# Copying each gathered block's scores at once, in place of a pause between gathers

## The chip, the cores and the metric

The kernel runs on one core of a Trainium2 chip. The core has five engines with a queue each: TensorE (matmul; its weight loads are listed apart as PEld), VectorE (DVE), ScalarE (ACT), GpSimd (POOL) and SyncE (SP), and 16 DMA engines that they share. The metric is the device time of one execution in microseconds (us).

## The reference

Four graph layers over 3,125 nodes of 128 features and 50,000 edges follow one another, each on `relu(layernorm(x))` and each added to `x`. The change touches the fourth, an attention layer with four heads, which runs twice, once with each end of the edges as receiver:

```python
def _attention_aggregate(h_proj, sender, receiver, attn_vec, num_nodes):
    h_sender = h_proj[sender]
    h_receiver = h_proj[receiver]
    e = einsum('ehd,hd->eh', h_sender, attn_vec[:, :HD]) + einsum('ehd,hd->eh', h_receiver, attn_vec[:, HD:])
    e = leaky_relu(e, NEG_SLOPE)
    e_max = segment_max(e, receiver)
    alpha = exp(e - e_max[receiver])
    alpha_sum = segment_sum(alpha, receiver)
    alpha = alpha / (alpha_sum[receiver] + EPS_SOFTMAX)
    return segment_sum(h_sender * alpha[..., None], receiver)
...
h_in = _attention_aggregate(h_proj, src, dst, a_in, n)
h_out = _attention_aggregate(h_proj, dst, src, a_out, n)
```

## The kernel before

The edges have been sorted by receiver tile in earlier layers. For the attention layer they lie in chunks of 128 edge slots: 416 chunks for the first direction (d=0) and 448 for the second (d=1). The bound of chunks is fixed, 50,000 edges do not fill them, and what is left over at the end of each direction is padding. Eight chunks (`GROUP`) are a group, so there are 52 and 56 groups, 108 in all, numbered through by n; two groups are a slot of the top pass, four a lap of the later ones.

**The table.** For each direction SP writes a table `T_att` to device memory: for every node its 128 projected features and 12 more numbers, the sender's scores of four heads in three bf16 parts each (`ROW_ATT` = 140 numbers, 560 bytes).

**The stream on GpSimd (`stream_pool`).** `gather(n)` issues eight indirect DMAs, one per chunk, each bringing 128 rows of the table by the indices in `idx` into a block of `ring1`; `ring1` has three buffers of a group each. Each of the eight raises `landed1` of its buffer by 16 when it has landed. Behind each gather stands a pause: a `nop` that raises the semaphore `paused`, and a wait for that value. `keep(n)` waits until all eight gathers of the group have landed and then copies the 12 score columns of the eight blocks (128 partitions x 8 x 12) as bf16 to `sE`, which raises `scores_here` by one. The order on GpSimd's queue is gather(0), gather(1), keep(0), gather(2), keep(1) and so on over both directions without a break. From the fourth group on, a gather first waits until SP has stored the buffer's former contents (`spilled1`) and until their scores are copied (`scores_here`).

**SP (`spill_sp`)** stores every landed group to `spill` in device memory; ScalarE later loads it back from there, in the weighted pass.

**The top pass (`top_act`, `top_pe`, `top_dve`)** follows the stream a group at a time. ScalarE's `bring` waits for `scores_here` >= n + 1 and copies the group's scores into `score_buf` (L1068), VectorE writes the receiver's digits beside them (L1127, L1131), TensorE transposes them (`turn`, L1095), ScalarE takes the result out of PSUM (`take`, L1074), TensorE spreads the scores over receivers with masks (`mask`, L1106, four units a group), and VectorE takes the maximum over the edges (L1139, one reduction a unit). `turn` for the next half stands ahead of `mask` for the present one.

After the top pass of a direction come, for the same direction, `guard` (maxima per receiver, exponentials; L1160 to L1275) and `weighted` (the weighted sums; L1330 to L1413), and only then the top pass of d=1. GpSimd has no work in guard and weighted, so its stream goes on into d=1's chunks meanwhile; their scores go to `W`, those of d=0 to `h`.

GpSimd also issues the 400 scatters of an earlier sort (L1470), one behind another with no pause between them, and at the very start of the program a memset and a plain DMA that waits for it (L1460, L1461). `pool_link` makes an operation raise a semaphore and the next one wait for it.

Of the kernel before, what the change touches and what calls it, by code (L numbers as in the profile page):

```python
# [15 lines left out]
N_NODES, N_EDGES, D = 3125, 50000, 128  # L16
# [6 lines left out]
GROUP = 8  # L23
# [21 lines left out]
GB = (0, GR[0])  # L45
# [12 lines left out]
RING1 = 3  # L58
# [42 lines left out]
def gnn_kernel(nc, edges, x_in, consts, steps, weights, bias_cols, bias_rows, attn, out):  # L101
    with ExitStack() as ctx:
# [3 lines left out]
        def sem(name):  # L106
            return ctx.enter_context(nc.semaphore(name))
# [53 lines left out]
        def view(at, width, rows=P):  # L161
            return arena[0:rows, at:at + width]
# [55 lines left out]
        ring1 = view(24128, RING1 * GROUP * ROW_ATT).rearrange("p (b j f) -> p b j f", b=RING1, j=GROUP)  # L218
# [9 lines left out]
        def pairs(at, d):  # L228
# [15 lines left out]
        sE = [a[:, 0:SPLIT * e // 2].bitcast(BF16).rearrange("p (k c) -> p k c", c=SPLIT * HEADS)  # L244
              for a, e in ((h[:, :, :].rearrange("p t f -> p (t f)"), EDGE[0]), (W, EDGE[1]))]
# [47 lines left out]
        src_spread, src_turned, src_read = sem("src_spread"), sem("src_turned"), sem("src_read")  # L293

        table = {n: sem(f"table_{n}") for n in ("att0", "att1")}
        digits_ready, paused = sem("digits_ready"), sem("paused")
        round_done = sem("round_done")
        scatters_begun = sem("scatters_begun")

# [23 lines left out]
        scores_here, scores_brought = sem("scores_here"), sem("scores_brought")  # L323
        landed1 = [sem(f"landed1_{b}") for b in range(RING1)]
# [731 lines left out]
                    elu_dve(v, 8 + 6 * i + 4 + X + 1, X, "fc2", agg2T[:, :, cols(i, X)], ("res2", 4 * i + 2 + X + 1))  # L1056


        QUAD = 4
        UNITS = 2 * GROUP // QUAD  # L1060

        def top_act(a, d):

            def bring(i, half):
                n = GB[d] + 2 * i + half
                a.wait_ge(scores_here, n + 1)
                a.wait_ge(sT_summed, n + 1)
                a.copy(score_buf[:, half, :, 0:SPLIT * HEADS], sE[d][:, bass.ds(i * SLOTS + half * GROUP, GROUP), :]) \  # L1068
                    .then_inc(scores_brought, 1)

            def take(i, half):
                a.wait_ge(sT_summed, 2 + GB[d] + 2 * i + half + 1)
                bank = PS[0:SIGNS, (4 + 2 * half) * BANK:(5 + 2 * half) * BANK].bitcast(BF16)
                a.copy(sT[0:SIGNS, half * GROUP:(half + 1) * GROUP, :],  # L1074
                       bank.rearrange("p (j e) -> p j e", j=GROUP)).then_inc(sT_ready, 1)

            bring(0, 0)
            with a.Fori(0, ST[d] - 1) as i:
                bring(i, 1)
                take(i, 0)  # L1080
                bring(i + 1, 0)
                take(i, 1)
            bring(ST[d] - 1, 1)
            take(ST[d] - 1, 0)
            take(ST[d] - 1, 1)

        def top_pe(t, d):
# [10 lines left out]
            def mask(i, half):  # L1098
# [3 lines left out]
                for q in range(UNITS):  # L1102
                    s = half * GROUP + q // 2 * QUAD
                    t.wait_ge(reduced, n * UNITS + q + 1)
                    for hd in range(q % 2 * 2, q % 2 * 2 + 2):
                        last = t.matmul(PS[:, hd * BANK:(hd + 1) * BANK], pick[:, hd, :],  # L1106
                                        sT[:, s:s + QUAD, :].rearrange("p j e -> p (j e)"), start=True, stop=True)
                    last.then_inc(masked_ready, 1)
# [13 lines left out]
        def top_dve(v, d):  # L1122
# [12 lines left out]
            def reduce(i, half, units):  # L1135
                for q in units:
                    v.wait_ge(masked_ready, (2 * (SB[d] + i) + half) * UNITS + q + 1)
                    u = q % 2 * 2
                    v.tensor_reduce(cmax[d][:, u:u + 2, bass.ds(i * SLOTS + half * GROUP + q // 2 * QUAD, QUAD)],  # L1139
                                    PS[:, u * BANK:(u + 2) * BANK].rearrange("p (h k e) -> p h k e", h=2, k=QUAD),  # L1140
                                    AX_X, ALU.max).then_inc(reduced, 1)
# [138 lines left out]
        ALL_GROUPS = sum(GR)  # L1280

        def stream_pool(p):

            def gather(n):
                d, b = int(n >= GR[0]), n % RING1
                if n == 0:
                    p.wait_ge(order0_ready, 1)
                    for name in ("att0", "att1"):  # L1290
                        p.wait_ge(table[name], 32)
                if n >= RING1:
                    p.wait_ge(spilled1[b], 16 * (n // RING1))
                    p.wait_ge(scores_here, n - RING1 + 1)
                for j in range(GROUP):
                    k = (n - GB[d]) * GROUP + j
                    p.indirect_dma_start(out=ring1[:, b, j, :], out_offset=None, in_=T_att[d][:, :],  # L1297
                                         in_offset=bass.IndirectOffsetOnAxis(ap=idx[:, d, k:k + 1], axis=0)) \
                        .then_inc(landed1[b], 16)
                    p.nop().then_inc(paused, 1)  # L1300
                    p.wait_ge(paused, n * GROUP + j + 1)

            def keep(n):
                d, b = int(n >= GR[0]), n % RING1
                g = (n - GB[d]) * GROUP
                p.wait_ge(landed1[b], 16 * GROUP * (n // RING1 + 1))
                p.tensor_copy(sE[d][:, g:g + GROUP, :], ring1[:, b, :, D:]).then_inc(scores_here, 1)

            for n in range(ALL_GROUPS):
                gather(n)  # L1310
                if n:
                    keep(n - 1)
            keep(ALL_GROUPS - 1)

        def spill_sp(sp):
            with sp.Fori(0, ALL_GROUPS // RING1) as i:
# [137 lines left out]
        @block.gpsimd  # L1454
        def _(p):
            p.memset(x[:, TILES - 1, :], 0.0).then_inc(x_cleared, 1)
            p.memset(zeros[:, :], 0.0)
            p.memset(eps[:, :], 1e-5).then_inc(zeros_ready, 1)
            pads = view(28800, CH[0]).bitcast(I32)
            pool_link(p.memset(pads, 0))  # L1460
            p.dma_start(order0.rearrange("(p k) o -> p (k o)", p=P), pads).then_inc(pads_written, 16)  # L1461
            p.wait_ge(loaded_x, 16 * TILES)
            first_norm(p)
            p.wait_ge(placed, 1)
            first_split(p)
            count_pool(p)
            p.wait_ge(addr_ready, 1)
            p.sem_inc(scatters_begun)
            for j in range(EC):
                p.indirect_dma_start(out=order0[:, :], out_offset=bass.IndirectOffsetOnAxis(ap=addr[:, j:j + 1], axis=0),  # L1470
                                     in_=packed[:, j:j + 1], in_offset=None).then_inc(scattered, 16)
            p.wait_ge(scattered, 16 * EC)
            p.wait_ge(score_summed, 1)
            pool_link(p.memset(sT, 0.0))
            p.wait_ge(self_summed, 1)
            stream_pool(p)
# [355 lines left out]
```

## Time and profile before

| | |
|---|---|
| median of 3 runs | 3343.69 us (3343.07 to 3347.37) |
| the profiled execution | 3345.7 us |
| its span in the profile | 3343.9 us |
| VectorE busy | 2277.9 us (68%) |
| TensorE busy | 2195.4 us (66%) |
| GpSimd busy | 1651.9 us (49%) |
| ScalarE busy | 834.7 us (25%) |
| granted TensorE clock, mean | 0.826 |

The profile is one execution. The profiled execution's time is that of the whole run, the span runs from its first to its last recorded instruction; times within the trace count from the span's start. Sequencer work (semaphores, registers) is not counted as busy; where it is shown it bears a q behind the engine's name (POOLq). "Idle before" is the time an engine stood still ahead of an instruction, and the releaser named behind it is inferred from the semaphores.

### The profile page before, as it was taken

What the parts mean: (1) busy time and instruction counts of PE and PEld (TensorE: products, weight loads), DVE (VectorE), ACT (ScalarE), POOL (GpSimd) and SP (SyncE); (2) the same over time, 40 slices, a digit from 0 to 9 for tenths busy, and PEclk for the clock granted to TensorE, in tenths of its full rate; (3) what the DMA queues carried; (4) which work ended last, traced back from release to release, by engine and by line L of the source; (5) the groups of instructions that cost most, each with busy time, mean ns of one, the idle gap of its engine ahead of it and who ended that gap; (6) DMA issues with size and microseconds to landing.
All of it is one profiled execution on the core that took longest, in us unless ns stands there. A gap on an engine that the chain in (4) does not pass through costs nothing.

```text
span 3343.9 us, 47335 instructions
## 1 busy us (share of the span) xinstructions
PE 2195.4 (66%) x12658; PEld 1289.2 (39%) x12659; DVE 2277.9 (68%) x3122; ACT 834.7 (25%) x1389; POOL 1651.9 (49%) x1455
## 2 busy tenths in 40 slices
PE   0488877787895989995863544444466656648562
PEld 0233455454452445553443111111366621118562
DVE  8999888888558730055232454444987699999777
ACT  0099432332001020022100111111254422216341
POOL 7400133333048777778203777777877777700000
PEclk9799999999997999997886565555559989975897
DMA  2000011111442524400634433335348833520452
GB/s 71 0 0 0 28 46 39 44 44 39 147 138 80 168 56 100 90 6 1 146 71 80 115 115 112 112 113 107 96 142 280 265 110 111 100 31 0 152 178 74
DMA packets 195121, 301.57 MB, mean 90 GB/s; under 512 B 120540, under 2 KB 133818, under 8 KB 194922
## 3 DMA queue, kind: packets, MB, share of 16 engines
q1 hardware_dynamic: 138986, 175.88, 16.6%
q0 software_dynamic: 40512, 62.87, 10.5%
q10 hardware_dynamic: 15552, 61.94, 6.0%
q8 instruction: 36, 0.59, 0.1%
q14 instruction: 35, 0.29, 0.0%
HBM read 191.65 MB, written 88.01 MB: 84 GB/s over the span
## 4 chain that ended last, share of the span: by engine, by line
PE 40%; DVE 25%; issue 17%; POOL 5%; ACT 5%; DMA 4%; DVEq 1%; ACTq 1%; SPq 0%; POOLq 0%; PEldq 0%
PE PS L537 15%; PE PS L698 9%; PE PS L883 6%; POOL arena L1297 5%; DVE arena L1139 5%; ACT arena L513 4%; DVE arena L558 4%; DMA arena<-T_att,idx 3%; PE PS L972 3%; DVE arena L1195 3%; PE PS L475 2%; PE PS L959 1%; DVE arena L373 1%; PE PS L1106 1%; PE PS L1241 1%
## 5 line engine op out<-in xcount | busy, mean ns | idle before, releaser
L1297 POOL DMA_INDIRECT arena<-T_att,idx x864 | 843.8, 977 | 285.1 <-issue 126.9
L537 PE MATMUL PS<-arena 128*128 128x400 f16 (+2 forms) x4320 | 779.4, 331 | 275.4 <-issue 117.1
L537 PEld LDWEIGHTS PS<-arena 128*128 128x128 f16 (+2 forms) x4320 | 526.4, 157 | 519.4 <-issue 356.7
L1139 DVE TENSOR_REDUCE arena<-PS 128x1024 f32 (+1 forms) x432 | 502.4, 1213 | 303.1 <-PE PS L1106 302.9
L1470 POOL DMA_INDIRECT order<-arena x400 | 512.9, 1282 | 249.5 <-issue 249.5
L558 DVE TENSOR_SCALAR arena<-arena 128x1600 f16<-128x1600 f16 x448 | 386.4, 906 | 63.8 <-PE PS L537 59.6
L1106 PE MATMUL PS<-arena,pick 128*128 128x512 bf16 x864 | 333.8, 490 | 142.4 <-DVE arena L1139 137.9
L698 PE MATMUL PS<-arena 128*128 128x512 f16 (+1 forms) x1575 | 317.0, 360 | 95.4 <-issue 82.1
L632 POOL TENSOR_TENSOR rdeg<-rdeg,arena 128x1600 f32<-128x1600 f32 x48 | 159.5, 3323 | 314.0 <-ACT arena L616 314.0
L1095 PE MATMUL PS<-ident_b,score_buf 128*32 128x128 bf16 x864 | 89.2, 266 | 283.9 <-ACT score_buf L1068 274.5
L698 PEld LDWEIGHTS PS<-arena 128*128 128x128 bf16 x1575 | 147.6, 99 | 260.8 <-issue 108.7
L513 ACT ACTIVATE arena<-arena 125x128 f16<-125x128 f16 x600 | 186.1, 388 | 77.3 <-DVE arena L492 71.8
L1106 PEld LDWEIGHTS PS<-arena,pick 128*128 128x128 bf16 x864 | 61.2, 107 | 366.1 <-DVE arena L1139 323.8
L1095 PEld LDWEIGHTS PS<-ident_b,score_buf 128*32 128x32 bf16 x864 | 65.9, 118 | 349.4 <-issue 277.1
L1344 DVE TENSOR_TENSOR arena<-PS,key 128x1024 f32<-128x1024 f32 x108 | 132.3, 1225 | 89.5 <-PE PS L537 85.4
L1241 PE MATMUL PS<-ident_b,arena 128*128 128x128 bf16 x864 | 111.1, 309 | 89.0 <-issue 68.0
L616 ACT CAST arena<-PS 128x1600 f16<-128x1600 f32 x50 | 74.6, 1492 | 346.0 <-PE PS L537 346.0
L1074 ACT COPY arena<-PS 32x1024 bf16<-32x1024 bf16 x108 | 107.9, 999 | 208.7 <-PE PS L1095 208.7
L883 PE MATMUL PS<-arena 128*128 128x400 f16 x800 | 147.0, 337 | 10.8 <-DVE arena L860 8.8
L487 DVE TENSOR_SCALAR arena<-arena 125x448 f16<-125x448 f16 x400 | 152.7, 383 | 0.0
L972 PE MATMUL PS<-arena,W 128*128 (+1 forms) x384 | 136.3, 514 | 21.1 <-DVE arena L1002 10.4
L1273 ACT COPY arena<-PS 128x1024 bf16<-128x1024 bf16 x108 | 109.3, 1012 | 161.3 <-PE PS L1241 160.9
(258 smaller groups left out, 2681.5 us busy)
## 6 DMA issues: line engine op xcount, KB each, us to landing
spill<-arena SPq DMA_DIRECT2D x108, 560.0 KB, 3.0
arena<-spill ACTq DMA_DIRECT2D x108, 560.0 KB, 4.0
arena<-A SPq DMA_DIRECT2D x50, 800.0 KB, 4.5
A<-arena SPq DMA_DIRECT2D x50, 400.0 KB, 2.4
arena<-A SPq DMA_DIRECT2D x50, 400.0 KB, 3.3
arena<-T_att,idx POOLq DMA_INDIRECT x864
order<-arena POOLq DMA_INDIRECT x400
T_att<-h SPq DMA_DIRECT2D x2, 1600.0 KB, 13.3
```

What stands on the lines that cost most here:

```text
L513: last = a.activation(B0[:, g, j, k, :], eq0[:, g, j, :], ACT.Copy, scale=sort_v[:, 2 + k, c])
L537: return t.matmul(where, lhsT, rhs, start=False, stop=True, skip_group_check=True)
L558: v.tensor_scalar(oh_d[s], steps_h, dst_in[:, bass.ds(RING_D * i + s, 1)], None, ALU.is_equal) \
L632: p.tensor_tensor(at, at, stage[c % RING_A], ALU.add).then_inc(cell_counted, 1)
L698: last = t.matmul(PS[:, a0:a1], narrow[s][:, k, :], strips[g % RING][:, a0:a1], start=(k == 0 and s == 0), stop=(k == TILES - 1 and s == S ...
L883: last = t.matmul(PS[:, at:at + w], wide[c][s][:, k, :], halves[n % HALVES][:, q * w:(q + 1) * w], start=(k == 0 and s == 0), stop=(k == T ...
L972: last = t.matmul(o, wt(name, c * H1 + ob * P), rhs, start=(n == 0), stop=(n == len(terms) - 1))
L1095: last = t.transpose(bank[:, j * P:(j + 1) * P], score_buf[:, half, j, :], ident_b[:, :])
L1106: last = t.matmul(PS[:, hd * BANK:(hd + 1) * BANK], pick[:, hd, :], sT[:, s:s + QUAD, :].rearrange("p j e -> p (j e)"), start=True, stop=True)
L1139: v.tensor_reduce(cmax[d][:, u:u + 2, bass.ds(i * SLOTS + half * GROUP + q // 2 * QUAD, QUAD)], PS[:, u * BANK:(u + 2) * BANK].rearrange(" ...
L1297: p.indirect_dma_start(out=ring1[:, b, j, :], out_offset=None, in_=T_att[d][:, :], in_offset=bass.IndirectOffsetOnAxis(ap=idx[:, d, k:k + ...
L1470: p.indirect_dma_start(out=order0[:, :], out_offset=bass.IndirectOffsetOnAxis(ap=addr[:, j:j + 1], axis=0), in_=packed[:, j:j + 1], in_off ...
```

## The change

`KEEPS` is 8 (= `GROUP`), so a part is one chunk. The pause behind each gather is gone. In its place the copy of the group before is cut into eight: behind gather j of group n comes the copy of block j of group n - 1 (128 partitions x 12), and GpSimd then waits until that copy has raised `scores_here`, which now counts copies and not groups. The wait for all eight landings of group n - 1 stands ahead of the first of the eight copies, that is, behind the first gather of group n. The waits for the buffer stand ahead of the group's first gather, as before. Behind the last group follow its eight copies. ScalarE's `bring` waits for the eighth copy of its group.

```diff
-        digits_ready, paused = sem("digits_ready"), sem("paused")
+        digits_ready = sem("digits_ready")
...
+        KEEPS = GROUP
...
             def bring(i, half):
                 n = GB[d] + 2 * i + half
-                a.wait_ge(scores_here, n + 1)
+                a.wait_ge(scores_here, KEEPS * n + KEEPS)
...
-            def gather(n):
+            def gather(n, part):
                 d, b = int(n >= GR[0]), n % RING1
-                if n == 0:
+                if n == 0 and part == 0:
                     p.wait_ge(order0_ready, 1)
                     for name in ("att0", "att1"):
                         p.wait_ge(table[name], 32)
-                if n >= RING1:
+                if n >= RING1 and part == 0:
                     p.wait_ge(spilled1[b], 16 * (n // RING1))
-                    p.wait_ge(scores_here, n - RING1 + 1)
-                for j in range(GROUP):
+                    p.wait_ge(scores_here, KEEPS * (n - RING1 + 1))
+                for j in range(part * GROUP // KEEPS, (part + 1) * GROUP // KEEPS):
                     k = (n - GB[d]) * GROUP + j
                     p.indirect_dma_start(out=ring1[:, b, j, :], out_offset=None, in_=T_att[d][:, :],
                                          in_offset=bass.IndirectOffsetOnAxis(ap=idx[:, d, k:k + 1], axis=0)) \
                         .then_inc(landed1[b], 16)
-                    p.nop().then_inc(paused, 1)
-                    p.wait_ge(paused, n * GROUP + j + 1)
-
-            def keep(n):
+
+            def keep(n, part):
                 d, b = int(n >= GR[0]), n % RING1
-                g = (n - GB[d]) * GROUP
-                p.wait_ge(landed1[b], 16 * GROUP * (n // RING1 + 1))
-                p.tensor_copy(sE[d][:, g:g + GROUP, :], ring1[:, b, :, D:]).then_inc(scores_here, 1)
+                g = (n - GB[d]) * GROUP + part * GROUP // KEEPS
+                w = GROUP // KEEPS
+                if part == 0:
+                    p.wait_ge(landed1[b], 16 * GROUP * (n // RING1 + 1))
+                p.tensor_copy(sE[d][:, g:g + w, :], ring1[:, b, part * w:(part + 1) * w, D:]).then_inc(scores_here, 1)
+                p.wait_ge(scores_here, KEEPS * n + part + 1)
 
             for n in range(ALL_GROUPS):
-                gather(n)
-                if n:
-                    keep(n - 1)
-            keep(ALL_GROUPS - 1)
+                for part in range(KEEPS):
+                    gather(n, part)
+                    if n:
+                        keep(n - 1, part)
+            for part in range(KEEPS):
+                keep(ALL_GROUPS - 1, part)
```

## Rows read from the trace of the kernel before

**Rows 1.** The page: engines, shares of the ending chain, SP's spill stores (landing last).

```profile
PE 2195.4 (66%) x12658; PEld 1289.2 (39%) x12659; DVE 2277.9 (68%) x3122; ACT 834.7 (25%) x1389; POOL 1651.9 (49%) x1455
...
PE PS L537 15%; PE PS L698 9%; PE PS L883 6%; POOL arena L1297 5%; DVE arena L1139 5%; ACT arena L513 4%; DVE arena L558 4%; DMA arena<-T_att,idx 3%; PE PS L972 3%; DVE arena L1195 3%; PE PS L475 2%; PE PS L959 1%; DVE arena L373 1%; PE PS L1106 1%; PE PS L1241 1%
...
spill<-arena SPq DMA_DIRECT2D x108, 560.0 KB, 3.0
```

**Rows 2.** Waits of ScalarE, 1808 to 2358: total us, times, longest.

```profile
ACT score_buf L1068 <- POOL h L1307: 527.5, 52, 68.9
```

**Rows 3.** GpSimd's instructions on `arena`: ns min/median/max, first and last start; idle until.

```profile
L1297 POOL DMA_INDIRECT arena<-T_att,idx x864: 938/944/5282, 1808.4 to 2931.4; - x173
...
L1307 POOL CAST W<-arena x56: 262/276/1919, 2356.6 to 2948.7; 128x96 bf16<-128x96 f32 x56
L1307 POOL CAST h<-arena x52: 270/275/282, 1828.1 to 2345.7; 128x96 bf16<-128x96 f32 x52
...
  POOLq L1300: 96.8, 315
```

**Rows 4.** Timeline of GpSimd, 2008 to 2013: start us, us, instruction, idle before.

```profile
2008.56 0.94 POOL L1297 DMA_INDIRECT arena<-T_att,idx  x1 [0.30 <-issue]
2009.80 0.94 POOL L1297 DMA_INDIRECT arena<-T_att,idx  x1 [0.30 <-issue]
2010.75 0.27 POOL L1307 CAST h<-arena 128x96 bf16<-128x96 f32 x1
2011.18 0.96 POOL L1297 DMA_INDIRECT arena<-T_att,idx  x1 [0.17 <-issue]
```

**Rows 5.** Busy time of each engine in d=1's top pass.

```profile
core 0: us, PE busy (x) PEld busy (x) DVE busy (x) ACT busy (x) POOL busy (x), PEclk, DMA share, GB/s
...
2684.00:2930.00 246.00, 152.03 (x804) 46.54 (x804) 242.12 (x300) 59.74 (x102) 190.94 (x216) 0.97 0.46 105
```

**Rows 6.** Waits of VectorE, 2690 to 2964.

```profile
DVE arena L1139 <- PE PS L1106: 3.6, 2, 3.2
```

**Rows 7.** Timeline of GpSimd, the end of the stream.

```profile
2931.41 1.08 POOL L1297 DMA_INDIRECT arena<-T_att,idx  x1 [0.30 <-issue]
2935.15 0.26 POOL L1307 CAST W<-arena 128x96 bf16<-128x96 f32 x1 [2.65 <-DMA arena<-T_att,idx]
2948.66 0.27 POOL L1307 CAST W<-arena 128x96 bf16<-128x96 f32 x1 [13.25 <-DMA arena<-T_att,idx]
```

**Rows 8.** Timeline of all engines, the end of d=1's top pass.

```profile
2948.96 0.27 ACT L1068 COPY score_buf<-W 128x96 bf16<-128x96 bf16 x1 [5.55 <-POOL W L1307]
...
2951.02 11.64 DVE L1139 TENSOR_REDUCE arena<-PS 128x1024 f32 x10
...
2951.39 0.62 PE L1095 MATMUL PS<-ident_b,score_buf 128*32 128x128 bf16 x8
```

**Rows 9.** The chain that ended last, end of d=0's top pass.

```profile
2348.33 9.14 DVE arena L1139 x8
```

**Rows 10.** The pauses' instructions on GpSimd's sequencer.

```profile
L1300 POOLq EVENT_SEMAPHORE  x864: 17/17/17, 1808.1 to 2925.5; - x173
```

**Rows 11.** Timeline of GpSimd, scatters of the sort.

```profile
1204.68 1.19 POOL L1470 DMA_INDIRECT order<-arena  x1 [0.30 <-issue]
1206.17 1.18 POOL L1470 DMA_INDIRECT order<-arena  x1 [0.30 <-issue]
```

**Rows 12.** Timeline of GpSimd, linked operations on whole tiles.

```profile
147.95 6.30 POOL L942 TENSOR_TENSOR rdeg<-h,arena 128x3200 f32<-128x3200 f32 x1
154.31 2.92 POOL L943 CAST arena<-rdeg 128x3200 bf16<-128x3200 f32 x1
```

**Rows 13.** Timeline of GpSimd, the first microseconds.

```profile
1.35 0.10 POOL L1458 MEMSET eps<- 128x2 f32 x1
1.38 0.45 POOL L1460 MEMSET arena<- 128x416 int32 x1
2.14 0.75 POOL L1461 DMA_DIRECT2D order<-arena  x1 [0.32 <-POOL arena L1460]
```

**Rows 14.** The chain that ended last, at the stream's start.

```profile
1790.96 16.59 DMA T_att<-parts
...
1807.61 0.53 issue
1808.14 0.02 POOLq L1300
1808.15 0.21 issue
1808.36 0.33 POOL arena L1297
```

**Rows 15.** The chain that ended last, one group's landing.

```profile
1999.67 2.54 DMA arena<-T_att,idx
...
2002.23 0.02 POOLq L1306
2002.25 0.07 issue
2002.32 0.04 POOL arena L1297
```

**Rows 16.** Busy time and DMA share by stretch; columns as in group 5.

```profile
1850.00:2336.00 486.00, 227.50 (x763) 69.00 (x760) 237.14 (x288) 55.22 (x95) 375.68 (x432) 0.54 0.41 113
...
2480.00:2680.00 200.00, 125.27 (x1255) 117.87 (x1255) 141.88 (x129) 78.74 (x108) 156.15 (x172) 0.92 0.81 259
...
2900.00:2920.00 20.00, 12.38 (x66) 3.72 (x66) 20.00 (x26) 4.70 (x8) 15.43 (x18) 1.00 0.92 68
2920.00:2935.00 15.00, 9.16 (x49) 2.70 (x48) 15.00 (x19) 3.52 (x6) 9.85 (x11) 1.00 1.05 81
2935.00:2948.00 13.00, 8.27 (x46) 2.58 (x46) 13.00 (x18) 2.17 (x3) 0.26 (x1) 1.00 0.89 40
```

**Rows 17.** DMA issues, 2480 to 2680: KB each, us to landing.

```profile
spill<-arena SPq DMA_DIRECT2D x19, 560.0 KB, 4.2
```

**Rows 18.** Timeline of GpSimd during d=0's guard.

```profile
2382.70 5.28 POOL L1297 DMA_INDIRECT arena<-T_att,idx  x1 [0.30 <-POOLq L1300]
```

## The prediction

> **What bounds the kernel now.** I read the page first. The chain that ended last passes through GpSimd's gathers and VectorE's max reductions [rows 1]; neither share says which stage would move, so I went by stage. The change lies in the gather stream of the fourth layer, which has two directions, d=0 and d=1.
>
> In the top pass of d=0, ScalarE's copy of the scores (L1068) waits 527.5 us for GpSimd's copy L1307 [rows 2]. The 52 copies of d=0 run from 1828.1 to 2345.7, one per group of eight gathers [rows 3]: 517.6/51 = 10.15 us a group. In it (timeline) a gather is 0.94 long, 0.30 idle, start to start 1.25; the copy begins with no idle after the eighth gather and the next gather 0.17 after the copy [rows 4]. So GpSimd itself is the bound there, end to end; 7 x 1.25 + 1.38 is the 10.15.
>
> In the top pass of d=1 it looks different. GpSimd had run ahead while VectorE did the rest of d=0, and VectorE is busy 242.1 of 246 us; its reductions wait only 3.6 us in all [rows 5, 6]. But the stream finishes barely in time. The last copy starts at 2948.66 [rows 7], ScalarE brings it by 2949.23 and TensorE turns it at 2951.39, when its queue comes to it; VectorE reduces without a gap until 2962.66 [rows 8]. So the stream has 2.2 us to spare (2951.39 - 2949.23). A stream later than that is late for the end of the kernel, and an early one gains in d=1 only what d=0 gained. Where the stream is the bound, its end costs 11.7 us from the last copy's start (2345.7) to the last of the eight reductions behind it, 2357.5, as in d=0 [rows 3, 9]; d=1 now has 14.0 there, so 2.3 of a delay vanish, the same slack seen from the other end. The eight are two groups: the transposes of the last slot's second half stand ahead of the masks of its first.
>
> **What the change removes.** 864 pauses: a nop that raises `paused` and a wait for it. The nop takes 17 ns of GpSimd's sequencer, and the last one ran at 2925.5, 5.9 us before the last gather began at 2931.4 [rows 3, 10]: the sequencer is several gathers ahead of the engine, so pauses lie under the running gathers. The 0.30 idle is the engine's own: the scatters L1470, with no pause between them, have the same 0.30 [rows 11]. I price the removal at nothing. 107 whole copies of 0.27 us go too; each lengthened its gather's step from 1.25 to 1.38, which is in the 10.15.
>
> **What it adds.** 864 copies of one row block each (128x12), and after each a wait until that copy is done, ahead of the next gather. For each gather:
> - gather: 0.96, as after a copy now [rows 4].
> - copy: not in the trace. The 128x96 one is 0.276 [rows 3], a 128x3200 cast of the same types 2.92 [rows 12]: 0.85 ns an element, so 84 fewer elements are 0.07 less, 0.20. Below it lies the smallest GpSimd operation at all, a memset of two elements, 0.10 [rows 13]; above, the present 0.28. I take 0.20, since casts show the larger fixed part.
> - copy's end to the next gather's start, now with a wait: not in the trace for a gather. Lower bound: 0.17, without a wait [rows 4]. Upper bound: a gather released with nothing queued; the table landed at 1807.55 and the gather began at 1808.36, 0.81 [rows 14]. Nearest row: the one GpSimd DMA that waits for the operation ahead of it, L1461, starts 0.32 after the memset [rows 13]. I take 0.30.
>
> The step is 0.96 + 0.20 + 0.30 = 1.46 against 1.25, so eight are 11.68.
>
> The 0.81 contains 0.53 between the wait's record and the first pause's record [rows 14], the sequencer's own time on one gather. It is hidden if the sequencer works on the waiting gather while the engine still runs, and added if the wait holds the sequencer. L1461's 0.32 leaves no room for 0.53 after the wait, but it is a plain DMA; no row of before shows a gather that waits for the operation ahead. The Trainium skill, Perfetto Trace Analysis, section "DMA Instruction — SWDGE (GPSIMD)", has it that a DMA from GpSimd is decoded and pushed first and then waits for its semaphore in a queue behind the sequencer; by that rule the 0.53 is hidden and the sum is the one below, by its opposite the second rival's.
>
> A second count goes by starts alone: 1.38 (gather, copy, gather) less 0.07 for the smaller copy plus the 0.06 of a linked step (from 147.95 + 6.30 to 154.31 [rows 12]) is 1.37, eight are 10.96 and with a landing wait of 0.32 (below) 11.3; 103 x 1.13 + 25 - 2 = 139 (terms below), 3483 us. It gives the lower end of the forecast's own range; for the value I stay with the DMA's row, since what follows the link there is a DMA. The same page of the Trainium skill, section "GPSIMD Engine Instruction", advises to time GpSimd by start-to-start spacing and not by reported durations; that would speak for 3483.
>
> **The landing.** Eight gathers used to stand between a group's last gather and its copy; now one does. The last gather of a group lands 2.54 after its start and is seen 0.1 later [rows 15], 2.65. The first small copy is ready at 1.46 + 0.96 = 2.42. So it waits some 0.2, with everything on GpSimd behind it. A group becomes 11.68 + 0.2 = 11.9, which is 1.73 more than now.
>
> **The sum.** Group 0 has nothing to copy and keeps its pace. Of 108 groups the last four are padding (448 chunks of 128 slots are 57,344, less 50,000 edges and some 3,200 slots, half a chunk for each of 50 cells, leaves 32 chunks): their gathers land slower than they are issued. The last begins at 2931.41 and its copy at 2948.66, 17.2 against the usual 2.5 [rows 7], with the DMA engines 0.9 to 1.05 busy at only 40 to 81 GB/s [rows 16]. Four groups take 40.6 + 14.7 = 55 us, 13.8 a group, already more than 11.9: the added work disappears there. Remaining:
> - 103 groups x 1.73 = 178.
> - Padding at the end of d=0, about 13 chunks by the same count (53,248 slots, 25 tiles), whose late landing is covered now: two groups x 2.5 = 5.
> - The stretch 2480 to 2680, where VectorE's other work brings the spilled rows back: the DMA share is 0.81 against 0.41 [rows 16] and a store lands in 4.2 instead of 3.0 us [rows 1, 17], so the landing wait grows by about 1.2 for some 15 groups: 18.
> - Eight small copies behind the last landing instead of one: 8 x 0.3 - 0.3 = 2.
> - The slack at the end of d=1: -2.
>
> The last copy comes 203 later, the end of the kernel 201. Of this 52 x 1.73 + 5 = 95 comes in d=0, where ScalarE's copy, TensorE's transposes and VectorE's reductions are all late with GpSimd. In d=1 VectorE starts 95 later and would finish by 2962.7 + 95 = 3058, but the last copy comes at 2948.7 + 203 = 3152, so GpSimd sets that end. Gathers stretched to 5.28 us while VectorE runs its wide copies after the top pass [rows 18] move with that stage: nothing. SP's spill waits on landings and stores as before; nothing is moved past SP's queue. The profiled execution took 3345.7 us (span 3343.9), the median is 3343.7; against the execution it is 3547, against the median 3545.
>
> **Rivals.**
> - The wait costs nothing extra (0.17 stays): step 0.96 + 0.20 + 0.17 = 1.33, landing wait 2.65 - 2.29 = 0.36, group 11.0; 103 x 0.85 + 25 - 2 = 111, 3455 us. For: 0.17 is a real gap. Against: L1461's 0.32. Chance 0.10.
> - The wait holds the sequencer: step 0.96 + 0.20 + 0.81 = 1.97, no landing wait (2.93 is past 2.65), group 15.8; 103 x 5.65 + 4 x 2 + 2 - 2 = 590, 3934 us. For: 0.53 of sequencer time per gather is real. Against: L1461. Chance 0.13.
> - Faster: the 0.30 belongs to the pause after all (the profile puts 96.8 us of idle down to L1300 [rows 3]), and a gather with a 0.10 copy and a 0.10 link (0.06 in [rows 12]) steps at 0.94 + 0.20 = 1.14. The group is 9.1 plus a landing wait of 0.56 (2.65 - 1.14 - 0.95), 9.7; d=0 gains 52 x 0.45 = 23 less 5 for its padding, and VectorE allows no more than that in d=1: 18 less, 3326 us. A group is then 8 steps + 2.65 - 0.95 - one step; it decides from a step of 1.17 down, where the group is 9.92 and 52 x 0.23 - 5 comes to 7. Against: the scatters' 0.30 without pauses. Chance 0.03.
> - No change that can be told (within 0.2%, about 7 us, which is what the measurement resolves): a step of 1.17 to 1.19, 3344 us. Chance 0.02.
>
> **How the numbers follow.** The forecast has 0.72. Its own range is 3483 to 3661: the lower end is the count by starts, the upper a copy of 0.28, a gap of 0.32 and once a group 0.5 of exposed sequencer time, 8 x 1.56 + 0.5 = 13.0, 103 x 2.85 + 25 - 2 = 317. The range of 3400 to 3680 takes in the first rival, down to a copy of 0.15; it leaves out the sequencer rival and both last ones, 0.18. Slower holds 0.72 + 0.10 + 0.13 = 0.95, the same 0.02, faster 0.03.
>
> **What the profile after would show.** Right: gathers start 1.46 apart with a 128x12 cast of 0.20 at once behind each and 0.30 idle; copies of one group 11.9 after those of the one before; VectorE's reductions in d=1 wait on the stream in its second half, over 80 us where it was 3.6; the top pass of d=0 ends about 95 later, everything after the stream unchanged in length. A gap of 0.8 behind each copy means the second rival, 0.17 the first. Wrong would be: a stall at each first small copy of well over 0.2, or gathers no longer 0.96 once the queue behind them is short.

## The result and the profile after

The changed kernel takes 3546.84 us (median of 8 runs, 3544.34 to 3553.64) against 3345.76 for the kernel before in the same measurement (8 runs): 1.0605 times as long, 95% interval 1.0593 to 1.0617. Forecast were 3545, slower. The span of the profiled execution grew from 3343.9 to 3543.7. One execution of spread_pads below was in a slow state (6389.08 us) and counts in no time and no ratio here.

The page of the kernel after: the chain that ended last now runs for 18% through GpSimd's gathers and for 9% through their landings, where it had 5% and 3% [rows 1]. The gathers are L1298 here and were L1297 before, the copies L1308 and L1307.

```profile
PE 2221.2 (63%) x12658; PEld 1296.3 (37%) x12659; DVE 2278.2 (64%) x3122; ACT 834.9 (24%) x1389; POOL 1810.0 (51%) x2211
...
PE 33%; POOL 23%; DVE 16%; issue 12%; DMA 10%; ACT 5%; ACTq 1%; DVEq 0%; SPq 0%; POOLq 0%; PEldq 0%
POOL arena L1298 18%; PE PS L537 11%; PE PS L698 9%; DMA arena<-T_att,idx 9%; PE PS L883 6%; ACT arena L513 4%; DVE arena L558 3%; PE PS L972 3%; POOL W L1308 3%; POOL h L1308 2%; PE PS L475 1%; DVE arena L1196 1%; PE PS L959 1%; DVE arena L373 1%; DVE arena L489 1%
...
L1298 POOL DMA_INDIRECT arena<-T_att,idx x864 | 841.6, 974 | 283.0 <-POOL W L1308 117.8
```

GpSimd's timeline of the kernel after, one group's last gathers and the next one's first, where [rows 4] had one copy after eight gathers:

```profile
2004.06 0.95 POOL L1298 DMA_INDIRECT arena<-T_att,idx  x1 [0.27 <-POOL h L1308]
2005.01 0.21 POOL L1308 CAST h<-arena 128x12 bf16<-128x12 f32 x1
2005.49 0.95 POOL L1298 DMA_INDIRECT arena<-T_att,idx  x1 [0.27 <-POOL h L1308]
2006.44 0.21 POOL L1308 CAST h<-arena 128x12 bf16<-128x12 f32 x1
2006.92 0.96 POOL L1298 DMA_INDIRECT arena<-T_att,idx  x1 [0.27 <-POOL h L1308]
2008.05 0.19 POOL L1308 CAST h<-arena 128x12 bf16<-128x12 f32 x1 [0.17 <-DMA arena<-T_att,idx]
2008.51 0.96 POOL L1298 DMA_INDIRECT arena<-T_att,idx  x1 [0.27 <-POOL h L1308]
```

A gather of 0.95, a copy of 0.21 with no idle before it, 0.27 idle: 1.43 from start to start. The gather at 2005.49 is the last of its group; it lands 2.5 later, and the next group's first small copy, ready at 2007.88, starts at 2008.05.

The copies of the kernel after (first and last start), and what they waited for. A landing wait is the idle time of GpSimd ahead of a group's first copy, while that group's last gather has not landed; there are 94, 59.8 us in all.

```profile
L1308 POOL CAST W<-arena x448: 193/211/3592, 2437.0 to 3150.6; 128x12 bf16<-128x12 f32 x150
L1308 POOL CAST h<-arena x416: 193/211/213, 1819.5 to 2435.4; 128x12 bf16<-128x12 f32 x139
...
  DMA arena<-T_att,idx: 59.8, 94
```

The last copy of d=0 starts at 2435.4 (before 2345.7 [rows 3]), the last of all at 3150.6 (before 2948.7): 89.7 and 202.0 later. Who waited for the stream, first ScalarE from 1808 to 2460, then VectorE from 2780 to 3170 ([rows 2] had 527.5, [rows 6] 3.6):

```profile
ACT score_buf L1069 <- POOL h L1308: 617.8, 52, 70.9
```

```profile
DVE arena L1140 <- PE PS L1107: 115.0, 17, 10.5
```

The end of d=1's top pass in the kernel after, all engines, against [rows 7, 8]:

```profile
3148.81 2.03 POOL L1308 CAST W<-arena 128x12 bf16<-128x12 f32 x8 [4.36 <-DMA arena<-T_att,idx]
...
3150.87 0.27 ACT L1069 COPY score_buf<-W 128x96 bf16<-128x96 bf16 x1 [5.04 <-POOL W L1308]
...
3151.19 1.03 PE L1096 MATMUL PS<-ident_b,score_buf 128*32 128x128 bf16 x8 [0.54 <-ACT score_buf L1069]
...
3153.23 9.14 DVE L1140 TENSOR_REDUCE arena<-PS 128x8 f32<-128x1024 f32 x8 [1.10 <-PE PS L1107]
```

VectorE ends at 3162.4 instead of 2962.7, 199.7 later, and has the whole delay of the stream less 2.3. Behind that point nothing moved: 3543.7 - 3162.4 = 381.3 to the end, before 3343.9 - 2962.7 = 381.2.

Cut at the same groups in both traces (starts of each group's last copy), the 202.0 come from the stretches below; "under guard" means while the other engines run that stage.

| groups | before | after | more |
|---|---|---|---|
| start to group 0 | 1828.1 | 1829.5 | 1.4 |
| 0 to 49, d=0 | 497.3 | 577.1 | 79.8 |
| 49 to 51, padding of d=0 | 20.3 | 28.7 | 8.4 |
| 51 to 61, under guard | 120.1 | 144.8 | 24.7 |
| 61 to 82, under the weighted pass | 222.2 | 271.9 | 49.7 |
| 82 to 103, under d=1's top pass | 213.7 | 247.8 | 34.1 |
| 103 to 107, padding of d=1 | 47.0 | 50.8 | 3.8 |

### The profile page after: what moved, and what is told of

It reads as the page before. It is cut to its first block, busy times and chain, and to the rows that moved or that the text cites. A ratio compares the mean times of both kernels' runs of the same rounds, so it can differ in the third digit from the quotient of the medians.

```text
span 3543.7 us, 47122 instructions
## 1 busy us (share of the span) xinstructions
PE 2221.2 (63%) x12658; PEld 1296.3 (37%) x12659; DVE 2278.2 (64%) x3122; ACT 834.9 (24%) x1389; POOL 1810.0 (51%) x2211
## 4 chain that ended last, share of the span: by engine, by line
PE 33%; POOL 23%; DVE 16%; issue 12%; DMA 10%; ACT 5%; ACTq 1%; DVEq 0%; SPq 0%; POOLq 0%; PEldq 0%
POOL arena L1298 18%; PE PS L537 11%; PE PS L698 9%; DMA arena<-T_att,idx 9%; PE PS L883 6%; ACT arena L513 4%; DVE arena L558 3%; PE PS L972 3%; POOL W L1308 3%; POOL h L1308 2%; PE PS L475 1%; DVE arena L1196 1%; PE PS L959 1%; DVE arena L373 1%; DVE arena L489 1%
## 5 line engine op out<-in xcount | busy, mean ns | idle before, releaser
L1298 POOL DMA_INDIRECT arena<-T_att,idx x864 | 841.6, 974 | 283.0 <-POOL W L1308 117.8
L1107 PE MATMUL PS<-arena,pick 128*128 128x512 bf16 x864 | 353.4, 520 | 126.1 <-DVE arena L1140 120.6
L1069 ACT COPY score_buf<-h 128x96 bf16 (+1 forms) x52 | 14.1, 271 | 617.8 <-POOL h L1308 617.8
```

## The experiments

The ratios are to the kernel before, timed on the same chip, each with its 95% interval. "Group" is the median distance of two groups' first gathers in the first 50 groups (before 10.14, after 11.69).

**no_pause.** The kernel before without its pauses.

```diff
...
-                    p.nop().then_inc(paused, 1)
-                    p.wait_ge(paused, n * GROUP + j + 1)
```

> The kernel before with the 864 pauses (nop and wait) taken out, nothing else. If the pauses lie under the running gathers, as I priced them, gathers still start 1.25 us apart with 0.30 idle, a group takes 10.15 us, and the time is that of before within 0.2%. If the 0.30 belongs to the pause, a gather starts about 1.05 after the last, a group takes 8.5, the top pass of d=0 is some 80 us shorter and the time about 3265.

3341.68 us, ratio 1.0000 (0.9991 to 1.0009), group 10.13. Its timeline of GpSimd:

```profile
2008.75 0.28 POOL L1305 CAST h<-arena 128x96 bf16<-128x96 f32 x1
2009.19 0.96 POOL L1297 DMA_INDIRECT arena<-T_att,idx  x1 [0.17 <-issue]
2010.45 0.94 POOL L1297 DMA_INDIRECT arena<-T_att,idx  x1 [0.31 <-issue]
2011.69 0.94 POOL L1297 DMA_INDIRECT arena<-T_att,idx  x1 [0.30 <-issue]
```

The 0.30 stays without any pause. The 96.8 us that the profile put down to L1300 [rows 3] were an inferred releaser, not a cause. Taking the pauses out is worth nothing, and the whole change is what was put in.

**no_link.** The kernel after without the wait behind each copy.

```diff
-                p.wait_ge(scores_here, KEEPS * n + part + 1)
```

> The kernel after without the wait behind each small copy; the copies stay. If the wait itself costs, the idle between a copy and the next gather falls from 0.27 to 0.17, the step from 1.43 to 1.33, the landing wait grows to about 0.3, a group takes 10.95 in place of 11.7, and the time is about 3472. If the number of copies alone costs and the wait is hidden, nothing moves: 3547.

3461.93 us, ratio 1.0351 (1.0336 to 1.0367), group 10.90. GpSimd's timeline:

```profile
2004.93 0.20 POOL L1308 CAST h<-arena 128x12 bf16<-128x12 f32 x1
2005.30 0.96 POOL L1298 DMA_INDIRECT arena<-T_att,idx  x1 [0.15 <-POOL h L1308]
2006.25 0.21 POOL L1308 CAST h<-arena 128x12 bf16<-128x12 f32 x1
2006.62 0.96 POOL L1298 DMA_INDIRECT arena<-T_att,idx  x1 [0.16 <-issue]
```

The idle behind a copy falls from 0.27 to 0.16, the step to 1.32. So the waits alone cost 85 us (3547 to 3462), and the small copies without waits the other 119 (3462 against 3343 for the kernel before in the same measurement). It came 10 below the 3472 expected: the gap is 0.16 and not 0.17, the step 1.32 and not 1.33, and a group 10.90 instead of 10.95.

**keeps1.** One whole copy a group, with a wait.

```diff
-        KEEPS = GROUP
+        KEEPS = 1
```

> The kernel after with KEEPS = 1: one whole copy and one wait a group, behind its eight gathers, no landing wait left. If only the count of small copies with their waits costs, a group is 7 x 1.25 + 0.95 + 0.27 + 0.27 = 10.24, 0.1 over before: 5 us in d=0, the last copy 11 later, the end some 9 later, about 3355. If something else of the change costs (the missing pauses, another count of the semaphore), it stays well above that.

3352.78 us, ratio 1.0030 (1.0019 to 1.0041), group 10.24. It is the expected 10.24 and 0.10 over before: one wait a group, whose gather starts 0.27 behind the copy instead of 0.17. The last copy comes at 2958.8, 10.1 later, the time is some 10 us longer. Nothing else of the change costs.

**keeps4.** The same line with `KEEPS = 4`: copies of two blocks.

> The kernel after with KEEPS = 4: two gathers, a copy of two blocks, a wait, four times a group. By a cost per linked copy a group is 4 x 1.25 + 4 x 1.44 = 10.76, no landing wait, since two gathers stand between; 0.61 over before, so the last copy is 65 later and the end some 63: about 3406, less than half of the way to KEEPS = 8. If the cost lay mostly in the landing wait or in anything that comes once a group, it would be near 3547 or near 3343, not between.

3423.96 us, ratio 1.0241 (1.0225 to 1.0256), group 10.79. The group is as expected (10.76), the time 18 above. The last copy comes at 3030.6, 82 later and not 65. In groups 0 to 49 the excess is 31.9, 0.65 each; from 61 to 82, under the weighted pass, it is 19.8, 0.94 each; the two padding groups of d=0 take 6.3 and the ten under guard 7.8 where 1.2 and 6.1 were due. The landing wait is rare (11 times, 25.0 us in all) but not gone: 5.1 us of it come in d=0's padding, where the 5 us over the count are, some 5 under the weighted pass, and most of the rest in d=1's padding. There a landing takes longer than the two gathers that stand ahead of the wait.

**held.** The kernel after, with a nop behind each wait, so that the sequencer must see the copy done.

```diff
...
                 p.wait_ge(scores_here, KEEPS * n + part + 1)
+                p.nop().then_inc(held, 1)
+                p.wait_ge(held, KEEPS * n + part + 1)
```

> The kernel after with a nop behind each wait that follows a copy, so that the sequencer itself has to see the copy done before it turns to the next gather. This is the rival in which the wait holds the sequencer, built on purpose. By my reading of the 0.81 at the stream's start the idle behind a copy becomes about 0.8 instead of 0.27, the step 1.96, a group 15.7, the time 3950. If the sequencer's 0.5 a gather is hidden some other way, nothing moves from 3547.

3960.22 us (one run), span 3958.4, group 15.69. GpSimd's timeline:

```profile
2004.61 0.95 POOL L1298 DMA_INDIRECT arena<-T_att,idx  x1 [0.79 <-POOLq L1310]
2005.56 0.21 POOL L1308 CAST h<-arena 128x12 bf16<-128x12 f32 x1
2006.56 0.95 POOL L1298 DMA_INDIRECT arena<-T_att,idx  x1 [0.79 <-POOLq L1310]
```

This is the rival that the prediction gave 3934, and it costs about that much when it is real: 0.79 behind each copy. In the changed kernel the idle is 0.27, so there the other 0.52, the sequencer's own time on a gather, does lie under the running gather. The trace agrees with the Trainium skill's Perfetto Trace Analysis, section "DMA Instruction — SWDGE (GPSIMD)", on that: decode and push come ahead of the wait.

**late_first.** The kernel after with every copy of the group before one gather later.

```diff
                 for part in range(KEEPS):
                     gather(n, part)
-                    if n:
-                        keep(n - 1, part)
+                    if n and part:
+                        keep(n - 1, part - 1)
+                if n:
+                    keep(n - 1, KEEPS - 1)
```

> The kernel after with the eight copies of group n - 1 one gather later: none behind the group's first gather, one behind each of the next seven, and the eighth right behind the seventh copy. The landing wait then stands behind two newer gathers instead of one. If the landing wait is a cost of its own (0.2 a group, more while the spilled rows come back and in the odd groups of 12 to 13 us), it goes: a group 1.25 + 7 x 1.43 + 0.25 = 11.5 throughout, 17 us off d=0, some 25 off the stretch of the weighted pass, about 3500. If it only takes the place of time that GpSimd loses anyway, the time stays at 3547 less 5 to 10.

3537.91 us, ratio 1.0585 (1.0569 to 1.0602): 9 off, not 47. The landing waits did go, from 59.8 us to 13.7 (six of them), and groups 61 to 82 fell from 271.9 to 255.0. But the group in d=0 rose to 11.79. GpSimd's timeline shows the new hold, behind the two copies that now stand together (x2 merges them):

```profile
2004.57 0.95 POOL L1298 DMA_INDIRECT arena<-T_att,idx  x1 [0.27 <-POOL h L1308]
2005.52 0.47 POOL L1308 CAST h<-arena 128x12 bf16<-128x12 f32 x2
2006.52 0.96 POOL L1298 DMA_INDIRECT arena<-T_att,idx  x1 [0.53 <-POOL h L1308]
2007.78 0.94 POOL L1298 DMA_INDIRECT arena<-T_att,idx  x1 [0.30 <-issue]
```

Two copies of 0.21 take 0.47 and the gather behind them starts 0.53 after the second: I had reckoned 0.25 for the extra copy, it was 0.52 with the gap.

**seven.** late_first with the last two copies made one copy of two blocks; seven copies a group.

```diff
-        KEEPS = GROUP
+        KEEPS = GROUP - 1
...
+                w = 2 if part == KEEPS - 1 else 1
...
             for n in range(ALL_GROUPS):
+                gather(n, 0)
                 for part in range(KEEPS):
-                    gather(n, part)
+                    gather(n, part + 1)
                     if n:
                         keep(n - 1, part)
```

> As late_first, but the last two copies of a group, which stood one behind the other with a wait between, are one copy of two blocks: seven copies a group. In late_first the gather behind the two adjacent copies began 0.53 after the second instead of 0.27, and the second 0.05 after the first. If the sequencer can work ahead of only one waiting instruction, so that a waiting copy kept it from the gather behind it, the 0.53 goes back to 0.27, a group is 1.25 + 7 x 1.43 = 11.3 instead of 11.8, and the time is about 3484. If the 0.53 came from the group's own waits (spilled buffer, scores of the group before), it stays, a group is 11.5, and the time about 3512.

3484.20 us, ratio 1.0421 (1.0405 to 1.0437), group 11.29. GpSimd's timeline, the same place:

```profile
2010.43 0.95 POOL L1297 DMA_INDIRECT arena<-T_att,idx  x1 [0.27 <-POOL h L1307]
2011.38 0.22 POOL L1307 CAST h<-arena 128x24 bf16<-128x24 f32 x1
2011.87 0.95 POOL L1297 DMA_INDIRECT arena<-T_att,idx  x1 [0.27 <-POOL h L1307]
2013.13 0.94 POOL L1297 DMA_INDIRECT arena<-T_att,idx  x1 [0.30 <-issue]
```

The 0.53 is 0.27 again, though the group's own waits stand where they stood. So the 0.53 did not come from the group's own waits; it went when one waiting instruction no longer stood behind another. This fits a sequencer that gets only one waiting instruction ahead: in late_first the second copy waits for the first, and the gather behind it is worked on only once that wait is over. From the first copy's end to the gather that is 0.05 + 0.21 + 0.53 = 0.79, the same 0.79 as in held. It is inferred from these gaps; the trace has no record of the queue itself.

**spread_pads.** The kernel after; the row indices of the last 28 chunks of d=1 are the partition number instead of one row. The output is unchanged by it, since those slots are masked.

```diff
+            dve_link(v.tensor_copy(idx[:, 1, CH[1] - 28:CH[1]], pid.to_broadcast([P, 28])))
```

> The kernel after with the row indices of the last 28 chunks of d=1, which are padding, set to the partition number instead of one and the same row. If their late landing comes from all 128 rows of a gather being one table row, the last copies come at the usual pace (11.7 a group in place of 15.0, 14.0, 15.4) and the end some 10 us earlier, 3536. If it comes from the end of the stream in some other way, nothing moves: 3547.

3537.86 us (three runs), ratio 1.0578 (1.0559 to 1.0598), 9 less than the kernel after. The last four groups take 39.7 instead of 50.8 us, and the last copy's wait falls from 4.36 to 1.51:

```profile
3137.89 0.95 POOL L1298 DMA_INDIRECT arena<-T_att,idx  x1 [0.27 <-POOL W L1308]
3138.83 0.21 POOL L1308 CAST W<-arena 128x12 bf16<-128x12 f32 x1
3140.55 1.99 POOL L1308 CAST W<-arena 128x12 bf16<-128x12 f32 x8 [1.51 <-DMA arena<-T_att,idx]
```

So the padding lands late because the 128 partitions of a gather read one and the same row.

**act_keep.** The runs say that every copy on GpSimd's queue in d=0 costs, and that the pauses do not. This is the kernel before without pauses and with d=0's copies on ScalarE, straight out of the ring. Left out of the cut below: ScalarE's loop over d=0's slots is written out, and a gather's wait for a free buffer counts ScalarE's copies in d=0.

```diff
...
                 n = GB[d] + 2 * i + half
-                a.wait_ge(scores_here, n + 1)
+                if d == 0:
+                    b = n % RING1
+                    a.wait_ge(landed1[b], 16 * GROUP * (n // RING1 + 1))
+                    a.copy(sE[0][:, n * GROUP:(n + 1) * GROUP, :], ring1[:, b, :, D:]).then_inc(scores_kept, 1)
+                    a.wait_ge(scores_kept, n + 1)
+                else:
+                    a.wait_ge(scores_here, 2 * i + half + 1)
...
-                if n:
+                if n > GR[0]:
                     keep(n - 1)
```

> The kernel before without the pauses, and with ScalarE instead of GpSimd making the copies of d=0 out of the ring, ahead of its own copy of the scores. GpSimd then does nothing but gathers in d=0. If its queue is the bound there, a group falls from 10.15 to 8 x 1.25 = 10.0, the last copy no longer waits for the following group's gathers, and the time is 8 to 10 us below before, about 3334. If ScalarE's in-order queue becomes the hold, or the 0.13 of a copy was hidden, it stays at 3343 or goes above.

3334.44 us, ratio 0.9974 (0.9965 to 0.9983), group 9.99: a quarter of a percent less than before, and the group is shorter by the 0.15 that its copy took. The stream's last copy still waits for the padding's landings, 12.90 where it was 13.25 [rows 7]:

```profile
2926.31 0.94 POOL L1314 DMA_INDIRECT arena<-T_att,idx  x1 [0.30 <-issue]
2930.18 0.26 POOL L1322 CAST W<-arena 128x96 bf16<-128x96 f32 x1 [2.93 <-DMA arena<-T_att,idx]
2943.35 0.27 POOL L1322 CAST W<-arena 128x96 bf16<-128x96 f32 x1 [12.90 <-DMA arena<-T_att,idx]
```

**act_keep_pads.** act_keep, and every padding slot of both directions reads the row of its partition number.

```diff
-            pool_link(p.memset(pads, 0))
+            p.wait_ge(loaded_consts, 16)
+            pool_link(p.tensor_scalar(pads, pid.to_broadcast([P, CH[0]]), 256.0, None, ALU.mult))
...
-            v.tensor_scalar(dst_in, dst_in, 0.0, None, ALU.max)
+            spare = key[:, 0, 0:CH[1]]
+            dve_link(v.tensor_scalar(spare, dst_in, 0.0, pid, ALU.is_lt, ALU.mult))
+            dve_link(v.tensor_scalar(dst_in, dst_in, 0.0, None, ALU.max))
+            dve_link(v.tensor_tensor(dst_in, dst_in, spare, ALU.add))
```

> act_keep with the row index of every padding slot, in both directions, set to its partition number instead of 0; the sum is unchanged, since padding is masked by its key. In act_keep the last copy of the stream comes as late as the padding lets it (17 us after its gather), and VectorE's last two groups wait for it. If one row read by all 128 is the cause, as in spread_pads, both directions' last groups land 2.5 after their gathers: some 7 us less at the end of d=0, and in d=1 VectorE becomes the bound again: 3327. If VectorE already was the bound in d=1 and d=0's end hides it, it stays at 3334.

3323.83 us, ratio 0.9940 (0.9927 to 0.9954), the fastest of all. The last copy's wait:

```profile
2921.27 0.95 POOL L1314 DMA_INDIRECT arena<-T_att,idx  x1 [0.30 <-issue]
2922.22 0.28 POOL L1322 CAST W<-arena 128x96 bf16<-128x96 f32 x1
2923.80 0.27 POOL L1322 CAST W<-arena 128x96 bf16<-128x96 f32 x1 [1.29 <-DMA arena<-T_att,idx]
```

It comes 2.5 after the last gather, and VectorE's reductions in d=1 wait for nothing any more. d=0's top pass ends at 2338.9 instead of 2349.9, of which 4.3 are a stream that began that much earlier. It gained 3 more than expected; from d=0's end to d=1's first reduction there were 329.0 instead of 333.0. No run shows why; in other profiles of this case the same stretch took 324.5 to 333.8.

The groups in one line of sum: eight gathers alone are 8 x 1.249 = 9.99 (act_keep). Each small linked copy adds 1.432 - 1.249 = 0.183. Four make 10.72 (keeps4 has 10.79), seven 11.27 (seven has 11.29), eight 11.45 and with the landing wait 11.69 (after).

## Why the prediction came out as it did

- **GpSimd's queue is the bound of d=0, and of the end of d=1 once it is late.** Right. 103 of the groups pay, VectorE's waits went from 3.6 to 115.0 us, and of the stream's 202.0 the end has 199.7: the 2.3 of slack foretold.
- **The pauses cost nothing.** Right (no_pause, 1.0000).
- **The step of 1.46.** Slightly too long. The copy is 0.21 (0.20), the gap 0.27 (0.30), the gather 0.95 (0.96), the step 1.43. The second count, by starts alone, gave 1.37 and was further off, on the other side. Two slips of the working change nothing in the forecast: 7 x 1.25 + 1.38 is 10.13 and not 10.15 (a group measures 10.14), and at a step of 1.17 the group of the last rivals is 9.89 and not 9.92.
- **The landing wait of 0.2 a group.** Right in size: 0.23 (11.69 - 8 x 1.432). That moving it away would save time, which late_first assumed, held only where nothing new took its place; seven got it.
- **1.73 a group.** Mis-sized by the step: the usual group grew by 11.69 - 10.14 = 1.55. Over 103 groups that is 160 instead of 178, 18 too much.
- **Gathers stretched under guard: nothing.** This term failed. Groups 51 to 61 took 24.7 more where 15.5 is due, so 9.2 were missed. The small copies are stretched as well, not the gathers alone:

```profile
L1298 POOL DMA_INDIRECT arena<-T_att,idx x17 | 27.8, 1636 | 4.6 <-POOL W L1308 4.6
L1308 POOL CAST W<-arena 128x12 bf16<-128x12 f32 x18 | 13.8, 766 | 0.0
```

```profile
2472.45 3.59 POOL L1308 CAST W<-arena 128x12 bf16<-128x12 f32 x1
2476.31 2.44 POOL L1298 DMA_INDIRECT arena<-T_att,idx  x1 [0.27 <-POOL W L1308]
2478.74 2.89 POOL L1308 CAST W<-arena 128x12 bf16<-128x12 f32 x1
```

  (The kernel after: GpSimd by shape from 2447 to 2493, then its two longest copies, with the gather between them.) They end at 2476.04 and 2481.63, where two operations of VectorE on 128x3328 (L1185, 3.62 and 3.63 us) end at 2475.99 and 2481.58. Over the whole of groups 51 to 61 the 80 copies take 27.7 us where 80 x 0.21 is 16.8, so 10.9 too much; the gathers take 91.9 where the kernel before had 93.6, though each is 0.01 longer now, so they give some 2.5 back. That is 8.4 of the 9.2.
- **The weighted pass: 18.** 49.7 - 21 x 1.55 = 17.2. Right, and for the reason given: GpSimd's landing waits are 23.3 us there, 18.5 over the usual 21 x 0.23, and in late_first, where nearly all of them went, the stretch is 16.9 shorter. Smaller terms that the prediction left out, stretched copies and less stretched gathers among them, about cancel.
- **Padding of d=0: 5.** 8.4 - 2 x 1.55 = 5.3. Right. **Padding of d=1: absorbed, and 2 for eight copies.** 3.8 measured; the cause of the late landings, one row read 128 times, is shown by spread_pads.
- **Not foreseen:** in groups 0 to 49 and 82 to 103 single groups of 12 to 13 us, 79.8 + 34.1 - 70 x 1.55 = 5.4 in all. It comes from one gather in 104 that starts 1.73 behind its copy instead of 0.27; four of them lie in these groups, 4 x 1.46 = 5.8. In held the same gathers start 3.32 behind instead of 0.79, and the kernel before shows none in these groups. What GpSimd does there stays open.

So 203 against 202.0 is 18 too much in the step, against 9.2, 5.4 and 1.8 too little in three smaller terms and 1.4 at the start. The mechanism held; that the number met so closely owes something to errors of opposite sign. The rivals: the wait that holds the sequencer is real as a mechanism (held) and does not act in this kernel; the wait that costs nothing is refuted by the 85 us between no_link and after; the faster case by no_pause.

## What to carry to other kernels

On a queue that is itself the bound, an instruction in the gap between two others is not free, and a wait on it adds to it: here 0.18 us a small copy, eight in a group, where one copy a group had cost 0.15. Before an edit replaces a pause, look whether the pause is on the path at all; a sequencer that is ahead of its engine, here by 5.9 us at the last pause [rows 3, 10], hides it. The copy belonged on an engine that had stood waiting for it.

## What the runs showed of the hardware

- GpSimd's sequencer needs about 0.5 us for one gather (0.53 at the stream's start [rows 14]; 0.79 - 0.27 = 0.52 between held and after). With one copy and its wait ahead of the gather that time is hidden (0.27 idle). With a wait that the sequencer must see through itself (held), or behind two waited-for copies in a row (late_first), it shows: 0.79 and 0.53 idle.
- Ahead of one gather in 104 GpSimd stands idle longer: 1.73 instead of 0.27 in after, 3.32 instead of 0.79 in held. The cause is open.
- A gather whose 128 rows are one and the same table row lands at a slower pace than it is issued: 17.2 us after the last gather's start in the kernel before and 17.0 in act_keep, 2.5 with rows spread (act_keep_pads).
- A cast of 12 elements a partition takes 0.21 us, one of 24 elements 0.21 to 0.22 and one of 96 elements 0.28 us. Beside a VectorE operation on 128x3328 elements (3.62 us) the small one took 3.59 us and ended within 0.05 us of it.
